# Four layers of an audio network: one routing stage in place of five, a ternary network whose GpSimd work moves to other engines, and norms begun one stage earlier

## The edit

The five routing stages become one stage, `send_tokens`, in which each group of 512 tokens passes through projection, norm, turning, choice and sending, one step behind the group before it; GpSimd computes the norms' sums first and then issues the transfers. In the ternary network of L1 the pair sums and the low parts move from GpSimd to VectorE, the high parts from VectorE to ScalarE, and the pair sums of squares are gone, as TensorE averages all eight squares instead of four sums. The norms of groups 0 and 1 of L0 feed-forward, L1 attention, L1 feed-forward and L2 attention are computed in the stage before each, and `DONE=2` tells the stage so. The weights of L1 attention are loaded during the L0 feed-forward, those of L2 attention and feed-forward during the L1 feed-forward.

```diff
-def normed_mlp(k, src, w1, w2, b1, act, finish, gain=None, bias=None, split=False, coming=None, raw=None, turned=None, eps=None):
+def normed_mlp(k, src, w1, w2, b1, act, finish, gain=None, bias=None, split=False, coming=None, raw=None, turned=None, eps=None, DONE=0, fetch=()):
...
-                    if g + 1 < NG and m == 3:
-                        norm.var(pe, g + 1)
+                    if g + 1 >= DONE and m == 1:
+                        if g == NG:
+                            pe.wait_ge(s["threshold_ready"], 1)
+                        norm.mean(pe, g + 1 - DONE, at(x, (g + 1) % NG))
+                    if g + 1 >= DONE and m == 3:
+                        norm.var(pe, g + 1 - DONE)
                     if n < NSTEP:
                         raise_(n)
...
+                    if g + 1 >= DONE:
+                        own = g + 1 < NG
+                        if m == 1:
+                            norm.centre(dve, g + 1 - DONE, at(src if own else k.h, (g + 1) % NG), at(x, (g + 1) % NG))
+                        if m == 3:
+                            norm.scale(dve, g + 1 - DONE, at(x, (g + 1) % NG), gain if own else None, bias if own else None)
                     if g + 1 < NG:
-                        if m == 1:
-                            norm.centre(dve, g + 1, at(src, g + 1), at(x, g + 1))
-                        if m == 3:
-                            norm.scale(dve, g + 1, at(x, g + 1), gain, bias)
...
-                for g in range(NG):
-                    norm.pair(pool, g, at(src, g), at(x, g))
+                for g in range(DONE, NG):
+                    norm.pair(pool, g - DONE, at(src, g), at(x, g))
+                for g in range(2):
+
+                    pool.wait_ge(s["finished"], CC * (g + 1))
+                    norm.pair(pool, NG - DONE + g, at(k.h, g), at(x, g))

...
-def bitnet_ffn(k):
+def bitnet_ffn(k, fetch):
...
-               split=True, coming=k.io["L1_ffn"], raw=wide(k.b), turned=k.tern[:], eps=1e-6)
-
...
+
+def gated_sum(k, w, DONE=2):
...
                         mm.then_inc(s["out_ready"], 1)

-                for t in range(NG + 2):
-                    if t < NG:
-                        norm.mean(pe, t, at(x, t))
+                for t in range(1, NG + 2):
+                    if t >= DONE:
+                        norm.mean(pe, t - DONE, at(x, t % NG))
                     if 1 <= t <= NG:
-                        if t == 1:
-                            pe.wait_ge(s["weights_in"], 16)
-                        pe.wait_ge(s["normed"], CC * t)
+                        if t - 1 >= DONE:
+                            pe.wait_ge(s["normed"], CC * (t - DONE))
                         for m in range(4):
                             product(t - 1, m)
...
-def absmean_ffn(k):
+def absmean_ffn(k, DONE, AHEAD, fetch):
...
-        pairs, squares = k.sb(ctx, "pairs", [P, 4, G]), k.sb(ctx, "squares", [P, 2 * HC, G])
...
+                    sp.dma_start(to[:], come).then_inc(s["weights_in"], 16)
+                sp.wait_ge(s["weights_in"], 16 * len(fetch))

             @s.block.tensor
...
-                    for i in range(4):
-                        pe.wait_ge(s["squares_paired"], 4 * g + i + 1)
-                        nc.tensor.matmul(norm.var_bank, k.const("avg"), squares[:, HC * (g % 2) + 2 * i], start=i == 0, stop=i == 3).then_inc(s["squares_used"], 1)
+                        pe.wait_ge(s["log_ready"], NG - DONE)
+                    if g >= 2:
+                        pe.wait_ge(s["log_ready"], NG - DONE + g - 1)
+                    for m in range(HC):
+                        pe.wait_ge(s["squares_ready"], HC * g + m + 1)
+                        mm = nc.tensor.matmul(norm.var_bank, k.const("avg"), squares[:, HC * (g % 2) + m], start=m == 0, stop=m == HC - 1)
+                    mm.then_inc(s["squares_used"], 1)
...
                     q, r = n // HC, n % HC
                     if q >= 1 and r == MEAN - HC and q - 1 < NG:
                         hidden_mean(q - 1)
+                    if n in (26, 34):
+                        pe.wait_ge(s["minus_ready"], q)
+                        norm.mean(pe, NG - DONE + q - 3, at(x, q - 3))
                     if q >= 2 and r == VAR - 2 * HC and q - 2 < NG:
                         hidden_var(q - 2)
+                    if n in (30, 38):
+                        pe.wait_ge(s["var_log"], q - 1)
+                        norm.var(pe, NG - DONE + q - 3)
                     if n < NSTEP:
                         raise_(n)
...
                     a.wait_ge(s["hidden_mean"], g + 1)
                     nc.scalar.activation(minus[:, g % 2], norm.mean_bank, ACT.Copy, scale=-part).then_inc(s["minus_ready"], 1)

+                def high(n):
+                    g, m = n // HC, n % HC
+                    a.wait_ge(s["hidden_centred"], n + 1)
...
-                x_high(0)
-                norm.square(a, 1, at(x, 1))
+                x_high(0), x_high(1)
                 x_middle(0)
...
                     dve.wait_ge(s["high"], n + 1)
                     if n >= 3:
                         dve.wait_ge(s["low"], n - 2)
                     nc.vector.scalar_tensor_tensor(rest[:, n % 3], hid[g % 2][:, m], gain[:, m:m + 1], hs[0][:, m], ALU.mult, ALU.subtract).then_inc(s["rest_ready"], 1)
+
+                def low(n):
+                    dve.wait_ge(s["middle"], n + 1)
+                    nc.vector.tensor_tensor(hs[2][:, n % HC], rest[:, n % 3], hs[1][:, n % HC], ALU.subtract).then_inc(s["low"], 1)
+
+                def pair_hidden(g, i):
+                    dve.wait_ge(s["hidden_ready"], g * HC + 2 * i + 2)
+                    if g:
+                        dve.wait_ge(s["hidden_mean"], g)
+                    nc.vector.tensor_tensor(pairs[:, i], hid[g % 2][:, 2 * i], hid[g % 2][:, 2 * i + 1], ALU.add).then_inc(s["hidden_paired"], 1)
...
-                norm.centre(dve, 0, at(h, 0), at(x, 0))
-                norm.scale(dve, 0, at(x, 0))
-                x_rest(0)
-                norm.centre(dve, 1, at(h, 1), at(x, 1))
-                x_low(0)
-                norm.scale(dve, 1, at(x, 1))
-                norm.centre(dve, 2, at(h, 2), at(x, 2))
-                x_rest(1), x_low(1)
-                norm.centre(dve, 3, at(h, 3), at(x, 3))
+                x_rest(0), x_low(0), x_rest(1)
+                norm.centre(dve, 0, at(h, 2), at(x, 2))
+                x_low(1)
+                norm.centre(dve, 1, at(h, 3), at(x, 3))
                 split_bias()
-                norm.scale(dve, 2, at(x, 2)), norm.scale(dve, 3, at(x, 3))
+                norm.scale(dve, 0, at(x, 2)), norm.scale(dve, 1, at(x, 3))
...
+                    if n == MEAN:
+                        pair_hidden(0, 0), pair_hidden(0, 1), pair_hidden(0, 2), pair_hidden(0, 3)
                     if 0 <= n - MEAN < NSTEP:
                         centre(n - MEAN)
                     if 0 <= n - MEAN - 1 < NSTEP:
-                        high(n - MEAN - 1), rests(n - MEAN - 1)
+                        rests(n - MEAN - 1)
+                    if 0 <= n - MEAN - 2 < NSTEP:
+                        low(n - MEAN - 2)
+                    if n % 2 == 0 and HC <= n - 2 < NSTEP:
+                        pair_hidden((n - 2) // HC, (n - 2) % HC // 2)
...
+                    if n in (27, 35):
+                        norm.centre(dve, NG - DONE + (n - 27) // HC, at(h, (n - 27) // HC), at(x, (n - 27) // HC))
+                    if n in (32, 40):
+                        norm.scale(dve, NG - DONE + (n - 32) // HC, at(x, (n - 32) // HC))
...
-                def pair_hidden(g, i):
-                    pool.wait_ge(s["hidden_ready"], g * HC + 2 * i + 2)
-                    if g:
-                        pool.wait_ge(s["hidden_mean"], g)
-                    nc.gpsimd.tensor_tensor(pairs[:, i], hid[g % 2][:, 2 * i], hid[g % 2][:, 2 * i + 1], ALU.add).then_inc(s["hidden_paired"], 1)
-
-                def pair_squares(g, i):
-                    pool.wait_ge(s["squares_ready"], g * HC + 2 * i + 2)
-                    own = squares[:, HC * (g % 2) + 2 * i]
-                    nc.gpsimd.tensor_tensor(own, own, squares[:, HC * (g % 2) + 2 * i + 1], ALU.add).then_inc(s["squares_paired"], 1)
-
-                def low(n):
-                    pool.wait_ge(s["middle"], n + 1)
-                    nc.gpsimd.tensor_tensor(hs[2][:, n % HC], rest[:, n % 3], hs[1][:, n % HC], ALU.subtract).then_inc(s["low"], 1)
-
-                for g in range(NG):
-                    norm.pair(pool, g, at(h, g), at(x, g))
-                for n in range(NSTEP + MEAN + 4):
-                    j = n - MEAN - 2
-                    if 0 <= j < NSTEP:
-                        low(j)
-                    if n % 2 == 0 and 0 <= n - 2 < NSTEP:
-                        pair_hidden((n - 2) // HC, (n - 2) % HC // 2)
-                    if n % 2 == 1 and 0 <= j - 2 < NSTEP:
-                        pair_squares((j - 2) // HC, (j - 2) % HC // 2)
+                for g in range(DONE, NG):
```

(137 more changed lines are left out.)

326 lines of the change are left out of this document (152 added, 174 removed).

## What the kernel has to compute

```python
# L0 ffn:  h = h + relu(LN(h) @ Tern(W1).T + b1) @ Tern(W2).T + b2
# L1 attn: h = h + gated linear attention over LN(h)
# L1 ffn:  hid = gelu(LN(h) @ Tern(W_fc).T)          # 256 -> 1024
#          h = h + (LN(hid) * ln_w + ln_b) @ Tern(W_proj).T
# L2 attn: h = h + softmax attention with rotary positions, over LN(h)
# L2 ffn:  x = x + attn;  h2 = layernorm(x, ln2_g, ln2_b);  flat = h2.reshape(-1, d)
gates = jax.nn.softmax((flat @ Wgate).astype(jnp.float32), -1).astype(flat.dtype)
_, top_inds = jax.lax.top_k(gates, TOPK)                       # 2 of 8 experts
mask = jnp.zeros((N, E), dtype=bool).at[jnp.arange(N)[:, None], top_inds].set(True)
pos = jnp.cumsum(mask.astype(jnp.int32), axis=0) * mask - 1    # place in the expert's queue
keep = (pos < capacity) & mask
exp_in = jnp.zeros((E, capacity, d), flat.dtype).at[e_flat, p_eff].set(flat[t_flat], mode='drop')
# ... each expert: two dense layers with gelu; rows are gathered back and weighted
```

## The kernel as it stood

| what | us |
|---|---|
| median of three runs (2478.67 to 2486.66) | 2483.68 |
| the profiled execution: its own time | 2480.11 |
| the profiled execution: its span | 2478.3 |
| first GpSimd sum of the L0 feed-forward stage, at | 400.88 |
| its first bf16 product, at | 417.35 |
| first GpSimd sum of the L1 attention stage, at | 521.30 |
| first GpSimd sum of the L1 feed-forward stage, at | 618.60 |
| first GpSimd sum of the L2 attention's first stage, at | 813.83 |
| first matmul of the routing's projection, at | 1240.65 |
| first load of the experts' rows, at | 1360.30 |

### Its profile

One profiled execution on the slowest core, in us unless ns is written; L12 is line 12 of the kernel. 1 busy time (PEld: TensorE's weight loads), 2 busy tenths in 40 slices (PEclk: granted clock), 3 DMA queues, 4 the chain that ended last, 5 costly groups with the idle time before them and its releaser, 6 DMA issues. The chain is left out here.

```text
span 2478.3 us, 26696 instructions
## 1 busy us (share of the span) xinstructions
PE 1920.8 (78%) x8049; PEld 1065.8 (43%) x8090; DVE 1405.4 (57%) x2278; ACT 1209.6 (49%) x2870; POOL 676.6 (27%) x520
## 2 busy tenths in 40 slices
PE   5695697988687789788970999747658999994587
PEld 3243242433232345344540666523325555553165
DVE  4346323753498369457941111157848999997434
ACT  3563332744544359436920112135657888886233
POOL 1000000011266333133205011100009888870000
PEclk8897898999898889999975999966758999996797
DMA  3000000000000400000003223120004120100201
GB/s 99 0 0 0 34 0 34 1 18 0 0 1 0 171 1 1 1 0 1 1 1 150 72 109 131 43 85 1 1 6 96 37 69 29 41 1 1 88 0 35
DMA packets 23501, 84.26 MB, mean 34 GB/s; under 512 B 3928, under 2 KB 7513, under 8 KB 18921
## 3 DMA queue, kind: packets, MB, share of 16 engines
q1 hardware_dynamic: 19448, 70.41, 8.5%
q0 software_dynamic: 3072, 8.46, 0.9%
q10 hardware_dynamic: 866, 3.95, 0.4%
HBM read 63.58 MB, written 19.22 MB: 33 GB/s over the span
## 5 line engine op out<-in xcount | busy, mean ns | idle before, releaser
L2769 PE MATMUL banks<-dbl,consts 128*128 128x512 f32 x512 | 242.7, 597 | 3.6 <-DVE c L2860 2.0
L2843 DVE TENSOR_TENSOR_SCAN hid<-banks,hid 128x1024 f32<-128x1024 f32 x86 | 196.0, 2284 | 23.5 <-ACT banks L2794 19.6
L2804 ACT ACTIVATE dbl<-banks,dbn 128x256 f32<-128x256 f32 x384 | 157.0, 473 | 78.5 <-PE banks L2760 77.6
L1930 ACT ACTIVATE hid<-banks,neg 128x128 f32<-128x128 f32 x512 | 180.8, 399 | 26.2 <-DVE neg L1954 25.4
L2240 ACT ACTIVATE hid<-banks,vecs 128x512 f32<-128x512 f32 x64 | 44.0, 687 | 179.6 <-PE banks L2210 179.6
L2760 PE MATMUL banks<-consts,hid 128*128 128x128 f32 x688 | 99.2, 280 | 29.9 <-DVE hid L2843 23.4
L1930 ACT ACTIVATION_READ_ACCUMULATOR hid<-banks,neg 128x1 f32 x512 | 121.8, 239 | 0.0
L2769 PEld LDWEIGHTS banks<-dbl,consts 128*128 128x128 f32 x512 | 87.9, 192 | 67.4 <-issue 62.2
L2210 PE MATMUL banks<-a,w 128*128 128x512 f32 x256 | 114.2, 605 | 1.3 <-DVE a L2250 1.3
L2220 PE MATMUL banks<-w,hid 128*128 128x256 f32 x512 | 112.6, 381 | 0.8 <-ACT hid L2240 0.8
L2760 PEld LDWEIGHTS banks<-consts,hid 128*128 128x128 f32 x688 | 79.6, 143 | 62.4 <-DVE hid L2843 39.2
(11 more groups left out here) (509 smaller groups left out, 4574.3 us busy)
## 6 DMA issues: line engine op xcount, KB each, us to landing
w<-in_moe SPq DMA_DIRECT2D x16, 1024.0 KB, 7.4
x<-b_rows SPq DMA_DIRECT2D x32, 256.0 KB, 3.2
c<-rows_in SPq DMA_DIRECT2D x8, 520.0 KB, 9.0
weights<-in_L_ffn SPq DMA_DIRECT2D x1, 4104.0 KB, 12.4
b<-in_L_ffn SPq DMA_DIRECT2D x2, 2048.0 KB, 8.5
rows_in<-c SPq DMA_DIRECT2D x2, 2048.0 KB, 9.8
rows_back<-c SPq DMA_DIRECT2D x2, 2048.0 KB, 18.2
scale<-b_rows SPq DMA_DIRECT2D x16, 256.0 KB, 3.2
```

The costliest lines, as they stand in the source:

```text
L1930: ins = nc.scalar.activation(e[:, c, h * N:(h + 1) * N], src[:, h], ACT.Exp, bias=neg[:, c, h:h + 1], accum_out=tot[:, c, h:h + 1])
L2769: mm = nc.tensor.matmul(yT[a], k.const("ident"), zT[i % 2][:, 2 * a:2 * a + 2].rearrange("p b m -> p (b m)"), start=n == 0, stop=n == ST - 1)
L2804: ins = nc.scalar.activation(zT[i % 2][:, b], hT[u][:, t * C:(t + 1) * C], ACT.Copy, scale=dbn[:, g * BG + b, ST + n:ST + n + 1])
L2843: v.tensor_tensor_scan(fold(h), fold(dA[i % 2]), fold(h), 0.0, ALU.mult, ALU.add).then_inc(s["scanned"], 1)
```

## Measured

The kernel now needs 2.8% less time.

| kernel | median of its runs, us | ratio to before, 95% interval |
|---|---|---|
| before | 2483.68 (2478.67 to 2486.66) | |
| changed | 2412.61 (2412.11 to 2412.97) | 0.9715, 0.9695 to 0.9735 |

A forecast was written before the change was run, and what follows sets the result against it. No single engine was taken to bound the kernel, but serial stage starts and the routing's row of stages; 25 (routing) + 40 (starts) + 8 (ternary network) = 73 us less, so 2411 us, range 2380 to 2445.

The forecast's parts named there:

- The two large causes: Stage starts, where TensorE stands during one norm, forecast net 40 us less; the routing's row of stages, 25 us less.
- a third term that missed: Ternary network without GpSimd: 8 us less forecast for its steady part and its start together.
- Routing: First projection matmul to experts' first load: three quarters of 32 transfers go out during later choices; 120 to 95 us.
- the time per group: In the one-stage routing: four steps of some 15 us, set by turning, choosing and scaling in a ring.
- Starts of stages: L0 and L1 feed-forward 11 us less each, L1 attention 8, L2 attention some 15, 5 added earlier; net 40 less.
- Ternary network: L1 feed-forward: without GpSimd, TensorE's waits and VectorE's longer operations go; 8 us less for steady part and start together.
- the forecast's 15 us for them: Ternary network: TensorE gets 16 more float32 products, 15 us by the rate of the squares' line.
- the failed step: Ternary network: TensorE waits on GpSimd's low parts, 1432 ns each; without GpSimd that wait goes.
- The strongest way to end slower: Squares and early norms stall TensorE behind ScalarE, routing's small operations eat its overlap: about 2500 us; slower had chance 0.03.

## Looking back

### Why the prediction came out right

The time forecast was 2411 us and 2412.61 was measured, but not because each term was right. The two large causes are right in kind: starts of stages in which TensorE stood while one norm passed through all engines, and transfers with nothing beside them. Their sizes, and a third term that missed, cancelled: 25 us forecast for the routing and 35 measured, 40 for the starts and 32 to 34, 8 for the ternary network and nothing. That the sum came within 2 us is luck.

- **Routing: right in mechanism, too small in size.** The forecast was 25 us from sending three quarters of the transfers while later groups are chosen: 18 us to the first group's norm, four steps of 15 us, 10 us for the last eight transfers and 5 us to land, which make 93 us and were put down as 95. From the first projection matmul to the experts' first load the traces show 119.65 us before and 84.68 changed, 35.0 less. The term that was mis-sized is the time per group: 12.5, 12.2 and 11.3 us between the groups' places. The first norm was done after 18.5 us, and from the last place to the first load it took 17.75. That the overlap is the cause is shown by the kernel that holds all transfers until the last place is known: it loses 31 us again, 2443.41 us, while its way to the last place takes the same 66.7 us. With the new routing alone the kernel before took 2446.28 us, 33.4 less.

- **Starts of stages: right in mechanism, too large in size.** A net 40 us were forecast: 11 in L0's feed-forward, 8 in L1 attention, 11 in L1's feed-forward, 15 in L2 attention, less 5 for norms' products that move into the dense layers of L0 attention. The stages changed by 8.6, 7.4, 13.6 and 9.8 us, less 5.2. In L0's feed-forward the first product comes 10.5 us earlier, 6.0 us after the stage's start where it was 16.5, and the stage got 8.6 us shorter; where the rest went wasn't traced. In L1's feed-forward the parts of the first group are ready 4.7 us after the start, forecast 5, where it was 16.6. In L2 attention the first product starts 0.04 us after the stage where it took 12.2, and the front of that attention shrank from 86.6 to 76.2 us; 15 was too much. The sum is shown by a kernel that has the new routing, early norms and early weights, with the ternary network's operations on their old engines: 2414.64 us, 31.6 less than with the new routing alone.

- **Ternary network: the step that failed.** The forecast said that with GpSimd out of it TensorE would no longer wait for low parts, and counted 8 us less for its steady part and its start together, beside the 11 us of the early norms. Made alone, this move took the kernel to 2488.22 us, 8.5 more than before, of which 2.3 are in the stage itself (197.50 us for 195.23). Undone in the changed kernel, the stage takes 180.74 us for 181.59. The relief of VectorE is real, 115.85 to 81.22 us of work in the steady part, but TensorE's work rises from 102.89 to 112.95 and ScalarE's from 63.89 to 82.35, and the steady part takes 131.33 us for 132.19. The wait for the low parts did not go, it shrank: TensorE stood 24.3 us for GpSimd's low parts before, 17.9 for VectorE's with the move alone and 17.0 in the changed kernel, where VectorE stood 38 us for ScalarE's high parts. What TensorE saved in waiting, its products for the eight squares took: the forecast's 15 us for them was near, 10.1 in the steady part and 3.1 in the tail, which grew from 9.3 to 12.4 us. So the failed step is the claim that the wait would go with GpSimd, not the price of the products.

- **What the forecast didn't price: the weights.** Early norms need early weights. Before, the weights landed while the norm ran. With the weights loaded late and the norms early the changed kernel takes 2425.30 us against 2412.12 on the same chip, 13.2 more: TensorE waits 5.5 us in L1 attention and 10.0 in L2 attention for the load. The starts' 32 to 34 us hold this 13.

- **The strongest way to end slower**, about 2500 us, was that squares and early norms stall TensorE's list behind ScalarE and that the routing's small operations, issued four times over, eat its overlap. The first is there but small: the ternary network's steady part takes 137.09 us in the changed kernel where the move alone took 131.33, with 7 us of early norms' products in it and a wait of 2.3 us for ScalarE. The start, 22.0 us shorter, outweighs it. The second did not come: VectorE's instructions up to the last place rose from 127 to 209, and the way there got 2.7 us shorter.

The main cause of the measured outcome is double. Of the 67.5 us between the two profiled spans, 30 to 31 are transfers that now run while later tokens are chosen, shown by holding them, and about 32 are stage starts freed by norms and weights prepared one stage earlier, shown by the kernel that has only these and the routing. The rest is the routing's shorter way in one stage, 4 to 5 us by the traces. Moving the ternary network off GpSimd gave nothing in its stage.

The clock went with it. In the first 53.8 us of the ternary network before, in which TensorE waited again and again, its granted clock was 0.78 of 2.4 GHz on average, and a norm's product for the squares took 982 ns on average. In the 31.8 us that the same stretch takes now the clock was 0.95 and such a product took 605 ns. How much of the 22.0 us is the clock's isn't shown; in another execution of the changed kernel the stretch took 31.8 us at 0.89.

### What to carry to other kernels

At each stage boundary, ask what TensorE's first product waits for; if a row-wise norm, it can be computed for the first groups in the tail of the stage before, and the weights have to come early with it: without that, 13 of about 32 us were lost again here. A long row of small transfers is cheap when each group is sent as soon as its places are known; measure the place-to-place time against the sending time first. Moving work off a slow engine is worth a run by itself: here it relieved VectorE of 35 us of work in the steady part and shortened that part by 0.9.

### What the runs showed of the hardware

**VectorE and GpSimd hold each other up.** Timeline of the kernel before, GpSimd and then VectorE in the ternary network:

```profile
739.55 1.55 POOL L1464 TENSOR_TENSOR c<-rest,b 128x512 bf16<-128x512 f32 x1 [5.31 <-ACT b L1305]
741.07 1.72 POOL L1460 TENSOR_TENSOR squares<-squares 128x512 f32<-128x512 f32 x1
```

```profile
738.22 0.68 DVE L1370 TENSOR_TENSOR hid<-hid,minus 128x512 f32<-128x512 f32 x1
738.82 0.48 DVE L1377 TENSOR_SCALAR b<-hid,vecs 128x512 bf16<-128x512 f32 x1
739.34 0.75 DVE L1384 SCALAR_TENSOR_TENSOR rest<-hid,vecs,b 128x512 f32<-128x512 f32 x1
740.01 1.64 DVE L1370 TENSOR_TENSOR hid<-hid,minus 128x512 f32<-128x512 f32 x1
741.58 1.50 DVE L1377 TENSOR_SCALAR b<-hid,vecs 128x512 bf16<-128x512 f32 x1
```

The same sum takes 0.68 us with GpSimd idle and 1.64 beside it, the scaled copy 0.48 and 1.50; without GpSimd, all 32 centrings took 0.68 to 0.69 us. The Trainium skill, "SBUF — State Buffer", section "SBUF: two separate sides", says that the two engines share a port pair as an exclusive lock: of a GpSimd operation and a VectorE operation in a 2-port mode or with two inputs in on-chip memory, the one that starts first holds the pair for its whole length, and the other is blocked. The trace agrees: the sum, which has two such inputs, and the copy are lengthened by nearly the same amount, 0.96 and 1.02 us, and not in proportion to their length.

The issue of a transfer was long beside such an addition too, in the kernel before, when VectorE adds the residual:

```profile
1310.34 4.42 DVE L2055 TENSOR_TENSOR h<-h,x 128x4096 f32<-128x4096 f32 x1 [0.54 <-PEq L64]
...
1311.07 4.74 POOL L2049 DMA_INDIRECT rows_in<-nat,to_row  x1 [50.34 <-PEq L64]
```

That issue took 4.74 us where the others took 0.96, and it ended 1.05 us after the addition. In the changed kernel, where four shorter additions do the same work, two issues took 1.68 and 1.97 us. No run moved the additions away, so the cause is read from these times alone.

**Code that wasn't touched changed by 2 us with the granted clock.** The fronts of both attentions (norms, first products, rotation), in the kernel before and then in that with the ternary network's work moved alone:

```profile
813.81:900.44 86.63, 71.09 (x184) 36.11 (x184) 35.84 (x49) 26.15 (x49) 29.55 (x53) 0.91 0.30 122
991.67:1127.66 135.99, 109.99 (x389) 54.71 (x386) 70.09 (x107) 46.81 (x127) 36.45 (x57) 0.95 0.00 0
```

```profile
818.44:906.95 88.51, 73.53 (x184) 36.79 (x184) 35.85 (x49) 26.27 (x49) 29.55 (x52) 0.89 0.29 120
998.69:1137.14 138.45, 112.47 (x388) 55.79 (x386) 70.10 (x107) 46.79 (x127) 36.42 (x57) 0.92 0.00 1
```

The same instructions, the same work of VectorE, ScalarE and GpSimd, and 1.9 and 2.5 us more with a clock of 0.89 for 0.91 and 0.92 for 0.95. Such a shift is as large as the network's own change, so a small difference is read from the stage and not from the total. What decides the clock there wasn't tried.
